# A fused RWKV and mixture-of-experts block: shared results kept on chip instead of added to memory between scatters

### What does this kernel compute?

```python
x = x + _layernorm(_L0_attn_ref(_layernorm(x), ...))   # RWKV attention, x is (4, 1024, 512)
x = x + _layernorm(_L0_ffn_ref(_layernorm(x), ...))

def _L0_ffn_ref(hidden_states, ...):          # E=64 experts, K=6 per token, capacity 128
    idx, wts = _router(x, gate_w, e_bias)
    shared = _relu2(x @ shared_up_w.T) @ shared_down_w.T     # 512 -> 1024 -> 512
    routed = _moe(x, idx, wts.astype(x.dtype), w1, w2)       # 512 -> 256 -> 512 per expert
    return (shared + routed).reshape(orig)
```

### What does the change do?

The adding stores of tiles 3 to 5 are gone. The shared results of tiles 3 to 6 stay in four SBUF tiles and that of tile 7 stays in PSUM. The tail takes the tiles in the order 0, 1, 2, 3, 4, 7, 5, 6: tiles 0 to 2 are loaded whole, tiles 3 and 4 by two adding loads of GpSimd, and for tiles 7, 5 and 6 TensorE adds the loaded routed sums by products with the identity into PSUM, which VectorE and ScalarE then read. Gathers are issued one expert further ahead (five instead of four, still with four buffers). In the tail VectorE takes over two of GpSimd's four small operations per tile. `x1` of tiles 0 to 3 is loaded as the last four experts end.

```diff
-X1_EARLY = {24: 0, 40: 1}
+O_ORDER = [0, 1, 2, 3, 4, 7, 5, 6]
+O_ADDED, O_SUMMED = (3, 4), (7, 5, 6)
-        youts = [v_sb] * (NT - 2) + [xin, v_sb]
+        youts = [v_sb] * (ROUTED + 1) + [hb, sr, xin]
+        o_y = [hT, xres[:, :, :], xnd[:, :, :], v_sb[:, :, :], hb[:, :, :]] + [by_row_tile(weights[:, n, :]) for n in (5, 6, 4)]
+        o_from = o_y[:5] + [banks[0], y_bank, y_bank]
...
     # sync queue, each expert
+                sp.wait_ge(S["e_down"], e + 1)
                 if within(e, WB):
-                    sp.wait_ge(S["e_down"], e + 1)
                     load_expert("w2", w2_sb, e + WB)
+                else:
+                    load_x1(e - (E - WB))
...
     # TensorE
+            def o_sum(n, k):
+                pe.wait_ge(S[f"ysh_loaded{k}"], 16)
+                if k == 5:
+                    pe.wait_ge(S["relu_ready"], SJ * NT)
+                    pe.wait_ge(S["e_gated"], E)
+                if k == 6:
+                    pe.wait_ge(S["o_normed"], ST * (O_ORDER.index(7) + 1))
+                for s in range(ST):
+                    if k != 7:
+                        pe.matmul(o_from[k][:, s, :], ident[:, :], youts[k][:, s, :], start=True, stop=False)
+                    mm = pe.matmul(o_from[k][:, s, :], ident[:, :], o_y[k][:, s, :], start=False, stop=True)
+                mm.then_inc(S["o_summed"], 1)
...
     # GpSimd
-            def add_shared(k):
-                pool.wait_ge(S["yout_ready"], ST * (k + 1))
-                pool.dma_start(ysh_by_tile[k], youts[k][:, :, :], accum_op=ALU.add).then_inc(S["shared_added"], 16)
-                pool.wait_ge(S["shared_added"], 16 * (k + 1 - ROUTED))
             def expert(e):
                 q = e % EB
-                if within(e, EB):
-                    gather(e + EB)
+                if first(e):
+                    gather(EB)
+                if within(e, EB + 1):
+                    gather(e + EB + 1)
                 pool.wait_ge(S["e_gated"], e + 1)
...
-                k = added_shared_before(e)
-                if k is not None:
-                    add_shared(k)
...
-            add_sums(NT - 2)
+            for k in O_ADDED:
+                add_sums(k)
-            def o_scale(k):
...
-                pool.tensor_scalar(rstd[:, w, :], mv[:, w, :, 1], EPS, None, ALU.add).then_inc(S["ln4_rstd"], 1)
-                pool.tensor_scalar(offset[:, w, :], mv[:, w, :, 0], -1.0, None, ALU.mult).then_inc(S["ln4_rstd"], 1)
...
     # VectorE, in o_moments
+                dve.tensor_scalar(rstd[:, w, :], mv[:, w, :, 1], EPS, None, ALU.add).then_inc(S["ln4_based"], 1)
+                dve.tensor_scalar(offset[:, w, :], mv[:, w, :, 0], -1.0, None, ALU.mult).then_inc(S["ln4_based"], 1)
...
     # VectorE, each expert
-                if within(e, EB):
-                    index_gather(e + EB)
+                if e == 0:
+                    index_gather(EB)
+                if within(e, EB + 1):
+                    index_gather(e + EB + 1)
```

More of the change, by code:

```diff
@@ L118, in sandwich @@
         blank_ready h_blank ysh_blank
-        raw_loaded0 raw_loaded1 raw_loaded2 raw_loaded3 ffn_hi ffn_split s_loaded ht_stored shared_added sd_negated sd_rest0 sd_rest1 sd_split gate_loaded bias_loaded
+        raw_loaded0 raw_loaded1 raw_loaded2 raw_loaded3 ffn_hi ffn_split s_loaded ht_stored sd_negated sd_rest0 sd_rest1 sd_split gate_loaded bias_loaded
         number_made number_ready causal_ready ones_ready seen_ready needles_ready
@@ L123, in sandwich @@
         gather_index scatter_index xd_turned xdT_ready e_up e_relu e_square e_down e_gated added
-        out_stored ln4_stats ln4_moments ln4_rstd o_joined o_normed o_ready o_added""".split()
+        out_stored o_summed ln4_stats ln4_moments ln4_based ln4_rstd o_joined o_normed o_ready o_added""".split()
         names += [f"{n}{q}" for n, b in (("w1_loaded", WB), ("w2_loaded", WB), ("xd_loaded", EB)) for q in range(b)]
@@ L221, in by_row_tile @@
             return w.rearrange("p (s c) -> p s c", s=ST)
-        o_y = [by_row_tile(wkv[:, n * ST * C:(n + 1) * ST * C]) for n in range(3)] + [by_row_tile(state_flat[:, 0:ST * C])] + \
-              [hT, xres[:, :, :], xin[:, :, :], v_sb[:, :, :]]
-        o_x = [hb[:, :, :], sr[:, :, :], xnd[:, :, :]] + [by_row_tile(weights[:, n, :]) for n in (4, 5, 6, 7, 0)]
+        o_y = [hT, xres[:, :, :], xnd[:, :, :], v_sb[:, :, :], hb[:, :, :]] + [by_row_tile(weights[:, n, :]) for n in (5, 6, 4)]
+        o_from = o_y[:5] + [banks[0], y_bank, y_bank]
+        o_x = [by_row_tile(wkv[:, n * ST * C:(n + 1) * ST * C]) for n in range(WB - 1)] + [by_row_tile(state_flat[:, 0:ST * C])] + \
+              [by_row_tile(weights[:, n, :]) for n in (7, 0, 1)] + [rw[:, :, :]]
         x_by_tile = t["x"].rearrange("(t s p) c -> t p s c", s=ST, p=P)
@@ L233, in sandwich, with o_slot @@
         out_by_tile = t["out"].rearrange("(t s p) c -> t p s c", s=ST, p=P)
-        def o_slot(k):
-            return 3 if k % 2 == 0 else 0
+        def o_slot(n):
+            return 3 if n % 2 == 0 else 0
         def y_of(tau):
@@ L274, in whole_h @@
             return hT if k == 0 else xres if k <= ROUTED else xin
-        def added_shared_before(e):
-            return {experts_until(SJ * (k + 1 - ROUTED) - 1) + 2: k for k in range(ROUTED, NT - 2)}.get(e)
         def last(tau):
@@ L429, in load_sums, with store_out @@
                 sp.dma_start(o_y[k], ysh_by_tile[k]).then_inc(S[f"ysh_loaded{k}"], 16)
-            def store_out(k):
-                sp.wait_ge(S["o_ready"], ST // 2 * (k + 1))
-                sp.wait_ge(S["o_added"], ST // 2 * (k + 1))
+            def store_out(n):
+                k = O_ORDER[n]
+                sp.wait_ge(S["o_ready"], ST // 2 * (n + 1))
+                sp.wait_ge(S["o_added"], ST // 2 * (n + 1))
                 sp.dma_start(out_by_tile[k], o_y[k]).then_inc(S["out_stored"], 16)
@@ L452, in _ @@
                     load_shared_h(rounded_before[e])
-                if e in X1_EARLY:
-                    load_x1(X1_EARLY[e])
             sp.wait_ge(S["added"], 16 * E)
[L457 to L460, removed]
+            for k in range(ROUTED):
                 load_sums(k)
             sp.wait_ge(S["up_done"], SJ * NT)
-            load_x1(3)
+            load_sums(7)
             load_x1(4)
+            load_sums(5)
             store_out(0)
+            load_sums(6)
+            load_x1(7)
+            store_out(1)
+            sp.wait_ge(S["down_done"], SJ * NT)
             load_x1(5)
-            store_out(1)
+            store_out(2)
             load_x1(6)
[L469 to L472, removed]
+            for n in range(3, NT):
+                store_out(n)
             sp.wait_ge(S["out_stored"], 16 * NT)
@@ L648, in down @@
                     pe.matmul(y_bank[:, s, :], hi, w_lo, start=False, stop=False)
-                    mm = pe.matmul(y_bank[:, s, :], lo, w_hi, start=False, stop=(j == SJ - 1))
+                    mm = pe.matmul(y_bank[:, s, :], lo, w_hi, start=False, stop=(j == SJ - 1 and k < NT - 1))
                 mm.then_inc(S["down_done"], 1)
@@ L738, in tile @@
                     table_add(NT - 1)
+            def o_sum(n, k):
[10 more added lines that the diff above has]
+                mm.then_inc(S["o_summed"], 1)
             for k in range(NT):
                 tile(k)
+            for n, k in enumerate(O_SUMMED):
+                o_sum(n, k)
         @block.scalar
@@ L974, in yout_read @@
                     act.wait_ge(S["ysh_stored"], 16 * k)
-                if ROUTED < k < NT - 2:
-                    act.wait_ge(S["shared_added"], 16 * (k - ROUTED))
+                if k == ROUTED + 1:
+                    act.wait_ge(S["tabled"], NT)
+                if k == ROUTED + 2:
+                    act.wait_ge(S["x1_stored"], 16 * NT)
                 if k == NT - 2:
                     act.wait_ge(S["h_lo_ready"], CK * NT)
-                if k == NT - 1:
-                    act.wait_ge(S["shared_added"], 16 * (NT - 2 - ROUTED))
                 for s in range(ST):
@@ L1059, in tile, with o_norm @@
                         o_norm(j - (SJ - 2))
[L1060 to L1065, removed]
+                if k < NT - 1:
+                    yout_read(k)
+            def o_norm(n):
+                k, w = O_ORDER[n], o_slot(n)
+                act.wait_ge(S["ln4_rstd"], 2 * (n + 1))
                 for s in range(ST):
-                    act.activation(o_y[k][:, s, :], o_y[k][:, s, :], ACT.Identity, scale=rstd[:, o_slot(k), s:s + 1],
-                                   bias=offset[:, o_slot(k), s:s + 1]).then_inc(S["o_normed"], 1)
+                    act.activation(o_y[k][:, s, :], o_from[k][:, s, :], ACT.Identity, scale=rstd[:, w, s:s + 1],
+                                   bias=offset[:, w, s:s + 1]).then_inc(S["o_normed"], 1)
             for k in range(NT):
                 tile(k)
-            for k in range(3, NT):
-                o_norm(k)
+            for n in range(2, NT):
+                o_norm(n)
         @block.gpsimd
```

(51 more changed lines are left out.)

### What does the profiler show before the change?

One profiled execution on the slowest core, in us unless ns is written; L12 is line 12 of the kernel. 1 busy time (PEld: TensorE's weight loads), 2 busy tenths in 40 slices (PEclk: granted clock), 3 DMA queues, 4 the chain that ended last, 5 costly groups with the idle time before them and its releaser, 6 DMA issues.

```text
span 1335.9 us, 15262 instructions
## 1 busy us (share of the span) xinstructions
PE 1161.8 (87%) x4912; PEld 763.1 (57%) x4912; DVE 762.6 (57%) x1949; ACT 598.6 (45%) x997; POOL 294.9 (22%) x287
## 2 busy tenths in 40 slices
PE   5997999899899987699999899969996999699970
PEld 3443434344344434478887777747774777477760
DVE  4698798988798997599889611202220212112274
ACT  2455656566565766734232333413331334133353
POOL 2010202111020111200000133323332333234256
PEclk9998999999899987799999899989997999799995
DMA  8400221222121225775442388788887888798399
GB/s 305 157 1 32 32 95 32 94 32 95 31 94 32 95 61 148 172 281 170 135 131 67 97 228 241 216 211 233 239 225 190 239 235 226 197 237 221 50 340 351
DMA packets 81101, 209.31 MB, mean 157 GB/s; under 512 B 10240, under 2 KB 10368, under 8 KB 78208
## 3 DMA queue, kind: packets, MB, share of 16 engines
q1 hardware_dynamic: 59408, 156.98, 34.9%
q0 software_dynamic: 21616, 51.39, 20.1%
HBM read 145.93 MB, written 62.42 MB: 156 GB/s over the span
## 4 chain that ended last, share of the span: by engine, by line
PE 33%; DMA 15%; DVE 4%; POOL 3%; issue 2%; ACT 1%; POOLq 0%; DVEq 0%; ACTq 0%; SPq 0%
DMA ysh<-k_sb,mixf 9%; PE bank L672 6%; PE bank L683 5%; PE bank L647 3%; PE bank L649 3%; PE bank L648 3%; PE bank L629 3%; PE bank L631 3%; PE bank L630 3%; DMA ysh<-v_sb 2%; PE bank L661 2%; DMA xnd<-h,mixf 1%; PE bank L491 1%; DMA xres<-h,mixf 1%; DMA xin<-h 1%
## 5 line engine op out<-in xcount | busy, mean ns | idle before, releaser
L534 PE MATMUL bank<-mix_ring,weights 128*128 128x512 f32 x768 | 341.6, 602 | 14.4 <-ACT xres L819 7.4
L534 PEld LDWEIGHTS bank<-mix_ring,weights 128*128 128x128 f32 x768 | 146.5, 193 | 198.4 <-issue 191.4
L1626 DVE TENSOR_TENSOR run_max<-run_max 128x256 f32<-128x256 f32 x64 | 27.2, 425 | 240.5 <-ACT run_max L998 240.3
L1184 POOL DMA_INDIRECT ysh<-k_sb,mixf x64 | 102.9, 1608 | 226.9 <-DMA ysh<-k_sb,mixf 96.5
L1600 DVE TENSOR_TENSOR k_sb<-k_sb 128x512 f32<-128x512 f32 x64 | 44.1, 688 | 180.4 <-ACT k_sb L964 180.3
L541 PE MATMUL bank<-weights,rw 128*128 128x512 f32 x256 | 118.2, 617 | 15.3 <-ACT sr L778 12.6
L629 PE MATMUL bank<-h_high,ffn_w 128*128 128x512 f32 x256 | 114.3, 446 | 2.9 <-ACT k_sb L964 2.8
L964 ACT ACTIVATE k_sb<-bank 128x512 f32<-128x512 f32 x64 | 38.2, 597 | 172.5 <-PE bank L631 172.4
L647 PE MATMUL bank<-ffn_w,s_split 128*128 128x512 f32 x256 | 113.4, 443 | 0.0
L672 PE MATMUL bank<-xnT,wkv 128*128 128x128 f32 x768 | 101.7, 290 | 0.1
L649 PE MATMUL bank<-ffn_w,s_split 128*128 128x512 f32 x256 | 101.2, 395 | 0.0
(11 more groups left out here) (212 smaller groups left out, 2008.7 us busy)
## 6 DMA issues: line engine op xcount, KB each, us to landing
wkv<-in_w SPq DMA_DIRECT2D x96, 512.0 KB, 4.8
state<-in_w SPq DMA_DIRECT2D x32, 512.0 KB, 4.4
xin<-in_x SPq DMA_DIRECT2D x8, 1024.0 KB, 5.3
xin<-h SPq DMA_DIRECT2D x8, 1024.0 KB, 6.4
xres<-in_x POOLq DMA_DIRECT2D x7, 1024.0 KB, 9.4
h<-hb SPq DMA_DIRECT2D x7, 1024.0 KB, 4.3
x<-xres SPq DMA_DIRECT2D x7, 1024.0 KB, 6.7
ht<-xnT SPq DMA_DIRECT2D x7, 1024.0 KB, 8.5
```

The source lines that it names most:

```text
L534: mm = pe.matmul(bank[:, d, :], W(j)[:, ck, d * P:(d + 1) * P], mix_slot(4 * j + ck), start=(ck == 0), stop=(ck == CK - 1))
L1184: pool.indirect_dma_start(t["ysh"], bass.IndirectOffsetOnAxis(ap=scatter_token[:, q:q + 1], axis=0), e_out[q], None, compute_op=ALU.add).t ...
```

### What were the times without the change?

| | us |
|---|---|
| median of three runs | 1332.87 (1328.75 to 1334.8) |
| profiled execution, its own time | 1337.57 |
| span of the profiled execution | 1335.9 |
| TensorE busy in the span | 1161.8 (87%) |
| VectorE busy | 762.6 (57%) |
| ScalarE busy | 598.6 (45%) |
| GpSimd busy | 294.9 (22%) |
| share of the longest chain: TensorE, DMA | 33%, 15% |

### What happened to the run time?

The edit saved 2.9% of the run time.

The kernel with the change takes 1293.89 us (median of four runs, 1293.42 to 1295.68) against 1333.83 us (four runs, 1328.75 to 1334.8) before, so 39.9 us less. The ratio worked out over all runs is 0.9711, 95% interval 0.9683 to 0.9738 (the quotient of the two medians is 0.9701). The span of the profiled execution falls from 1335.9 to 1292.3 us, 43.6 us. The profiled execution of before took 1337.57 us, 3.7 us above its median, so a difference between the stages of the two executions can be too large by up to that much.

The account below looks back on a forecast made before the run. TensorE was taken to set the pace with the experts, stalled when gathered rows waited behind adding stores in GpSimd's queue; the tail also counted. 1333 - 43 (expert stage) - 5 (tail) = 1285 us, range 1268 to 1308.

Parts of the forecast that it names:

- The two parts together pay some 43 us in the stage with the experts, as the stores are on the path: Routed experts, about 767 to 1256 us: three stalls cost 42.7 us idle plus 8 us clock; of 51 us, 43 kept.
- the lower clock at 8 us: Three stretches around the stores: granted clock falls to 0.90, 0.91 and 0.85, priced at 8 us over the three.
- The wait for the store makes everything else wait: GpSimd's queue, three times: an adding store of 10.54 us must land before a scatter and a 4.19 us gather.
- Part of the stall would come without a store: Second stretch, 951.44 to 1009.51 us: seven scatters take 8.3 us each, so 43 of 51 us are kept.
- the seven scatters that the prediction averaged to 8.3 us: Second stretch: seven scatters fill 951.44 to 1009.51 us, 8.3 us each.
- An earlier gather lets scatters lag by one expert more before TensorE notices: GpSimd's queue: a gather asked for one expert earlier allows about one expert more scatter lag; no separate size given.
- The tail gains 5 us, since 2 MB of x1 come before it and VectorE takes over work: Tail: 2 MB of x1 loaded earlier, about 6 us at 364 GB/s, two small operations to VectorE; 5 us kept.
- The feared way to the other side, scatters at 8.3 us each throughout: Expert stage: 63 scatters take 523 us against 489, kernel ends near 1362 us; chance of slower 0.03.

### Why was the prediction right, and where a step of it was wrong?

The main cause of the measured 39.9 us (1333.83 to 1293.89) is that no adding store of 1 MB stands any more in GpSimd's queue between two scatters: with the three stores left out of the kernel before, and nothing else changed but the waits for them (so that the shared results of tiles 3 to 5 are missing from its output), the time fell from 1330.58 to 1301.3 us, ratio 0.9776 (0.9748 to 0.9805). The earlier gathers pay only once the stores are gone: both together on the kernel before gave 1290.44 us, ratio 0.9696 (0.9649 to 0.9742), which can't be told from the whole change (0.9711, 0.9683 to 0.9738). How much of the rest is theirs stays open, since in the changed kernel the gathers put back to four ahead cost only 3.4 us, within the noise.

In what follows, the stage with the experts lasts from the first gather to the last gate, ScalarE's scaling of the last expert's result; the lag is the time from a gate to the scatter of the same result. Stages and waits come from one execution of each kernel; that of before took 3.7 us more than its median.

- **The two parts together pay some 43 us in the stage with the experts, as the stores are on the path: right, and about the right size.** The stage fell from 495.0 to 445.5 us, 49.6 us, of which up to 3.7 us can be owed to the one execution of before. The prediction had read 42.7 us of TensorE idle and priced the lower clock at 8 us, a price for which it gave no working, 51 in all, and kept 43 for both parts together. TensorE's waits for gathered rows fell by 38.1 us (48.4 to 10.3); the other 11.5 us are what is left for the clock and the rest. Between 860 and 900 us the granted clock rose from 0.90 to 1.00, between 950 and 1030 us from 0.91 to 0.98. The stores left out alone gave 33.7 us of the stage (495.0 to 461.3).
- **The wait for the store makes everything else wait: right for the larger half.** With the stores kept but sent to a place that no scatter touches, and no wait behind them, the kernel took 1312.68 us: 17.9 of the 29.3 us went with the wait and the address. The other 11.4 us came while a scatter was in flight together with the store's transfer: the next scatter followed after 13.1 us, 5.5 us without a store.
- **Part of the stall would come without a store: right.** Without the stores, and with gathers four experts ahead as before, TensorE still waited 19.6 us for gathered rows, more than the 8 us that the forecast had left for it; with the earlier gathers as well it was 10.0 us. Scatters beside a load of 1 MB took 10 to 12 us up to the next one, where most took 6 to 7. Two of these loads were of `x1`: the first of the seven scatters that the prediction averaged to 8.3 us ran beside one and took 10.4 us up to the next (951.44 to 961.84). The change moves these loads out of the middle of the stage, which the prediction did not reckon with there.
- **An earlier gather lets scatters lag by one expert more before TensorE notices: right as a mechanism, and it needs the other part.** The usual lag rose from 6 to 7 us to 12.5 to 13.5 us. Alone, on the kernel with its stores, the earlier gather gave a ratio of 0.9997 (0.998 to 1.0014); with the stores gone it gave 10.9 us (1301.3 to 1290.44). With the gathers put back to four ahead in the changed kernel, the time was 3.4 us more by the medians (1297.28), and the intervals overlap: 9.7 us more in the stage, less 7.0 us behind it.
- **The tail gains 5 us, since 2 MB of x1 come before it and VectorE takes over work: the step that failed, by 12 us.** Behind the last gate the kernel takes 86.8 us in place of 79.5. The forecast had priced those bytes at 364 GB/s as if the time in front of the tail were free, but that is where the last scatters run. Four loads of x1 start from 1192 us on, two scatters beside them take 8.02 and 7.70 us in place of about 5, and the last scatter starts 16.3 us after the last gate in place of 7.1. With the loads moved behind the scatters that became 10.5 us; about 6 us of the delay are thus theirs, and the earlier gathers seem to account for 2 to 3 us (9.5 us on the kernel before with the stores gone and the gathers earlier). The new tail itself, from the last scatter's start on, is 1.8 us shorter (72.35 to 70.51), not 5. Moving the loads did not change the time (1294.58 us), as x1 then came late for the tail; and since the kernel before with the old tail, no stores and the earlier gathers gave 1290.44 us, the new tail and its loads bring nothing that can be measured.
- **The feared way to the other side, scatters at 8.3 us each throughout: not so.** From the first scatter's start to the last one's they ran at 7.1 us each ((1221.79 - 774.75) / 63), and TensorE's longest wait for gathered rows was 4.4 us.

The Trainium skill, page "DMA: Bandwidth & Descriptors", section "Issuing engines are not separate DMA queues", says that DMAs started by different engines end up on the same 16 DMA engines and interleave there. The trace agrees: loads of x1 from the sync queue stretched GpSimd's scatters from about 5 to 8.02 us.

That the time came so near the forecast (1293.89 against 1285 us) is in part luck, as two misses offset one another: by the two executions 6.6 us more from the stage, 12.4 us less behind it. The 3 us that this leaves are no more than the 3.7 us by which the execution of before lay above its median.

### What carries over to other kernels?

Where a queue serves two purposes, price an item in it by what stands behind it: three adding stores of 1 MB cost 29.3 us, about 10 us each, because gathers and scatters waited in line, while the data they moved could stay on the chip. A deeper prefetch did not help here while something else in the same queue held it for longer (11 us) than the lead that was won (6.7 us); remove that first, then try the depth, and look at the end of the stage, where the lag that was allowed has to be waited for. A load put into a stretch of "free" bandwidth has a price if a transfer on the critical path runs there, and moving it on to the tail did not pay either.

### What did the runs show of the hardware that was not expected?

- A chain of scatters that has fallen behind near the start of a tile did not catch up while TensorE ran on, though TensorE hardly waited: in the changed kernel the lag stays between 12.5 and 14.7 us for most of each tile, with gathers four ahead between about 6 and 7 us. Each scatter then takes about as long as TensorE takes for an expert, 6.7 us. With the longer lag another wait appears: between 895 and 1200 us VectorE waited 30 times, 36.3 us in all, for a scatter to land before it wrote the index of a later one, of which there are four buffers; with the gathers put back to four ahead it did not wait for a scatter once. Why the lag stays where it is was not settled; no run isolated it.
- The same 16 DMA engines moved 269 GB/s at a share of 1.04 while five loads of 1 MB of routed sums, two of them adding, were under way (and from 1235 us on further loads), and 402 GB/s at 1.05 a little later, when the adding loads had landed (at 1243.4 and 1251.4 us). That is after; the windows' columns are as above. Whether the adding loads alone are the reason was not tried.

```profile
1228.00:1246.00 18.00, 12.80 (x57) 10.27 (x55) 10.96 (x26) 6.91 (x11) 6.37 (x8) 0.95 1.04 269
1250.00:1280.00 30.00, 20.96 (x44) 8.72 (x43) 21.59 (x66) 14.36 (x20) 19.71 (x20) 0.93 1.05 402
```
